# A reordered second-convolution stage, gates on un-normalised tokens, and two LayerNorms made inside layer 0's last tiles

**Profiler page.** The page is one execution under the profiler, slowest core; times in us unless marked ns, Lnnn a source line. Parts: engine busy times, 40 slices in busy tenths (PEclk is TensorE's granted clock), DMA queues, the critical chain, the costliest instruction groups (busy, mean ns, idle before and its releaser), DMA issues.

```text
span 856.6 us, 12356 instructions
## 1 busy us (share of the span) xinstructions
PE 594.1 (69%) x2805; PEld 461.2 (54%) x2805; DVE 598.3 (70%) x1719; ACT 489.2 (57%) x864; POOL 523.0 (61%) x524
## 2 busy tenths in 40 slices
PE   0079992443447999999984897674851699889970
PEld 0055652443435777787763686563640477667750
DVE  7799616889855777777664777674852288889891
ACT  0833215565517897798974566454540377777750
POOL 7344510377777778167777747776346047777775
PEclk9989995555559999999996978887965699999995
DMA  9926679944439999789963355552661614445410
GB/s 208 199 63 167 175 198 301 321 101 144 140 112 293 324 312 322 236 279 320 333 233 87 123 197 177 172 153 88 223 178 50 155 63 132 135 143 153 126 38 12
DMA packets 122580, 153.88 MB, mean 180 GB/s; under 512 B 16340, under 2 KB 90299, under 8 KB 121376
## 3 DMA queue, kind: packets, MB, share of 16 engines
q1 hardware_dynamic: 108352, 124.85, 49.9%
q0 software_dynamic: 13984, 28.46, 10.4%
q10 hardware_dynamic: 192, 0.02, 0.0%
HBM read 80.42 MB, written 70.42 MB: 176 GB/s over the span
## 4 chain that ended last, share of the span: by engine, by line
PE 37%; DVE 22%; issue 11%; ACT 10%; POOL 9%; DMA 6%; SPq 3%; POOLq 0%; DVEq 0%; ACTq 0%
PE banks L1461 9%; PE banks L1463 7%; PE banks L1462 7%; PE banks L1467 6%; POOL slots_scratch L711 4%; POOL rows_back L697 3%; PE banks L1524 3%; DMA tile_rows<-l_rows_scratch 3%; PE banks L1495 2%; PE banks L1494 2%; DVE ln_stats L1054 2%; DMA slots_scratch<-rows_out,slot 2%; DVE l_hidden_lo L1398 2%; DVE l_z_neg L1414 2%; ACT conv_w_hi L782 2%
## 5 line engine op out<-in xcount | busy, mean ns | idle before, releaser
L671 POOL DMA_INDIRECT l_rows_scratch<-rows,slots x128 | 129.1, 1009 | 76.9 <-issue 76.6
L697 POOL DMA_INDIRECT rows_back<-l_y_scratch,y_rows_of_tokens x128 | 136.3, 1065 | 62.6 <-issue 38.4
L747 POOL DMA_INDIRECT out_x<-l_out,rows_rest x80 | 87.0, 1087 | 26.1 <-issue 26.1
L711 POOL DMA_INDIRECT slots_scratch<-rows_out,slot x64 | 63.8, 997 | 55.4 <-ACT rows_out L912 21.3
L850 ACT ACTIVATE hidden<-banks,tile_w 128x512 f32<-128x512 f32 x92 | 63.3, 689 | 24.0 <-PE banks L1463 15.7
L1231 DVE TENSOR_TENSOR tile_x_lo<-banks,tile_x_hi 128x512 fp32r<-128x512 f32 x46 | 31.8, 692 | 57.1 <-ACT tile_x_hi L841 57.1
L1596 PE MATMUL banks<-image_hi,conv_w_sign 128*128 128x512 f32 x144 | 66.0, 458 | 2.6 <-DVE image_lo L1299 2.6
L1398 DVE TENSOR_TENSOR l_hidden_lo<-l_hidden,l_hidden_hi 128x512 fp32r<-128x512 f32 (+1 forms) x96 | 61.0, 636 | 5.5 <-ACT l_hidden_hi L982 5.4
L1596 PE MATMUL banks<-image_lo,conv_w_sign 128*128 128x512 f32 x144 | 63.9, 443 | 0.0
L1254 DVE TENSOR_TENSOR hidden_lo<-hidden,hidden_hi 128x512 fp32r<-128x512 f32 x92 | 62.5, 720 | 0.9 <-ACT hidden_hi L859 0.9
L1000 ACT ACTIVATE l_hidden<-banks,l_biases 128x512 f32<-128x512 f32 (+1 forms) x96 | 59.7, 622 | 4.9 <-PE banks L1463 4.2
(11 more groups left out here) (263 smaller groups left out, 1905.1 us busy)
## 6 DMA issues: line engine op xcount, KB each, us to landing
tile_w<-l_weights_scratch SPq DMA_DIRECT2D x46, 518.0 KB, 5.3
tile_rows<-l_rows_scratch SPq DMA_DIRECT2D x46, 272.0 KB, 6.0
l_y_scratch<-y_rows SPq DMA_DIRECT2D x46, 256.0 KB, 5.2
slots_scratch<-empty_row SPq DMA_DIRECT2D x8, 1290.0 KB, 15.0
l_weights_scratch<-l_w_split SPq DMA_DIRECT2D x16, 512.0 KB, 4.1
l_w_parts<-l_weights_scratch SPq DMA_DIRECT2D x8, 1024.0 KB, 5.7
rows_norm<-slots_scratch SPq DMA_DIRECT2D x8, 640.0 KB, 4.6
conv_w_raw<-in_L_conv_weight SPq DMA_DIRECT2D x4, 1152.0 KB, 16.8
```

What stands on the lines that cost most here:

```text
L671: nc.gpsimd.indirect_dma_start(out=xs, out_offset=bass.IndirectOffsetOnAxis(ap=pos[:, k, b, g:g + 1], axis=0), in_=rowb[:, b, g, :], in_of ...
L697: nc.gpsimd.indirect_dma_start(out=back[:, b % HALF, k, g, :], out_offset=None, in_=ys[0:(h + 1) * TH * N, :], in_offset=bass.IndirectOffs ...
L711: nc.gpsimd.indirect_dma_start(out=slots, out_offset=bass.IndirectOffsetOnAxis(ap=slot[:, p, g:g + 1], axis=0), in_=rows[p][:, g, :], in_o ...
L747: nc.gpsimd.indirect_dma_start(out=out_rows, out_offset=bass.IndirectOffsetOnAxis(ap=rB[q][:, k0 + t, C + 1:C + 2].bitcast(U32), axis=0), ...
```

**Timings so far.**

| what | before |
|---|---|
| median of three runs | 854.62 us (853.29 to 858.36) |
| the profiled execution | 858.45 us, its span 856.6 us |
| TensorE busy | 594.1 us, 69% of the span |
| VectorE busy | 598.3 us, 70% |
| ScalarE busy | 489.2 us, 57% |
| GpSimd busy | 523.0 us, 61% |
| chain of waits | TensorE 37%, VectorE 22%, issue 11%, ScalarE 10%, GpSimd 9%, DMA 6% |

**Computes.**

```python
x = x + L0_conv(_ln_c(x))            # unfold 3x3, einsum, batch norm, PReLU
t = to_tokens(x)
t = t + L0_ffn(_ln_t(t))             # logits = xf @ gate_w + gate_b; top 2 of 8; gelu(xf @ W1 + b1) @ W2 + b2
x = from_tokens(t)
x = x + conv3x3(_ln_c(x), sign(w))
t = to_tokens(x)
t = t + L1_ffn(_ln_t(t))             # logits = x @ gate_w + gate_b; argmax; place among tokens of the same expert,
                                     # dropped beyond C = 1.25 * T / E; relu(buf @ w1 + b1) @ w2 + b2
def _ln_t(v):
    m = mean(v, -1); s = var(v, -1)
    return (v - m) / sqrt(s + eps)
```

**Change tried.**

- The first constants: `constants()` on VectorE runs behind the fourth LayerNorm of the first convolution; five of the eleven zero fills move from GpSimd to ScalarE; the weights' high parts are made in the order in which the weights arrive.
- Gates: the mean over channels is subtracted from the gate weights once. The transposes and the gate then take the tokens as they are, and the logits are multiplied by each token's reciprocal deviation.
- Layer 0's routing: statistics, gate and choice of neighbouring images are ordered anew, and the second half's `y_rows` is made in tile 2.
- The last eight tiles of layer 0 are written out, and in them VectorE adds the gathered results of images 0 and 1 and makes their statistics; ScalarE normalises image 0 there.
- The second convolution: GpSimd issues all gathers ahead of all scatters; the scattered rows have four buffers and two semaphores; the engines' orders within an image are changed.

```diff
+    rows_23 = [sb(f"rows_out{i}", [P, NG, ROW]) for i in (2, 3)]
...
+    xn3 = [sb(f"x_norm3_{i}", [P, NG, C]) for i in range(2)]
...
         for n in range(6):
             tile(n, n // 4, n % 4)
-        with eng.Fori(1, NT0 // 4 - 1) as j:
+        with eng.Fori(1, NT0 // 4 - 2) as j:
             for i in range(2, 6):
                 tile(4 * j + i, j + i // 4, i % 4)
-        for n in range(NT0 - 4, NT0 + 2):
+        for n in range(NT0 - 8, NT0 + 2):
             tile(n, n // 4, n % 4)
+
+    def rows_free(eng, b):
+        if b >= 4:
+            eng.wait_ge(scat[b % 2], 16 * NG * (b // 2 - 1))
...
+            for t in (wmH, wmL):
+                nc.gpsimd.memset(part(t[:]), 0.0).then_inc(zeroed, 1)
+            for t in (xH, xL):
+                nc.gpsimd.memset(part(t[:, :, :, 0:1]), 0.0).then_inc(zeroed, 1)
+                nc.gpsimd.memset(part(t[:, :, :, TP - 1:TP]), 0.0).then_inc(zeroed, 1)
...
             def rows_away(b):
-                p = b % 2
+                p = b % 4
                 if b == 0:
                     pool.wait_ge(slots_filled, 16 * E)
-                else:
-                    pool.wait_ge(scat, 16 * NG * b)
+                if b >= 2:
+                    pool.wait_ge(scat[b % 2], 16 * NG * (b // 2))
+                pool.wait_ge(xn4_ok[0], b + 1)
+                pool.wait_ge(xn4_ok[1], b + 1)
                 pool.wait_ge(rows_ok, b + 1)
                 pool.wait_ge(slot_ok, b + 2)
                 for g in range(NG):
                     nc.gpsimd.indirect_dma_start(
...
-            rows_back(4)
-            rows_back(5)
-            rows_away(0)
-            rows_back(6)
-            rows_away(1)
-            rows_back(7)
-            for b in range(2, NB):
+            for b in range(HALF, NB):
+                rows_back(b)
+            for b in range(NB):
                 rows_away(b)
...
+            for t in (weS, *eS, *eL):
+                flat = t[:].rearrange("p a b c -> p (a b c)" if t is weS else "p b t -> p (b t)")
+                nc.scalar.activation(flat, nought[0:flat.shape[0], 0:1].to_broadcast(flat.shape), ACT.Copy).then_inc(zeroed_act, 1)
             tiles_hi(0)
 
-            act.wait_ge(zeroed, 3)
-            for a, b in PAIRS:
-                act.wait_ge(raw_in[a], 16)
-                nc.scalar.activation(main_w(wmH, a, b), main_raw(a, b), ACT.Copy).then_inc(cwH_ok, 1)
-            for q in range(NS):
-                nc.scalar.activation(edge_w(q), edge_raw(q), ACT.Copy).then_inc(cwH_ok, 1)
+            act.wait_ge(zeroed, 1)
+            act.wait_ge(zeroed_act, 5)
+            for x in HI_ORDER:
+                if x in PAIRS:
+                    act.wait_ge(raw_in[x[0]], 16)
+                    nc.scalar.activation(main_w(wmH, *x), main_raw(*x), ACT.Copy).then_inc(cwH_ok, 1)
+                else:
+                    nc.scalar.activation(edge_w(x), edge_raw(x), ACT.Copy).then_inc(cwH_ok, 1)
...
             for b in range(NB + 1):
-                if b > 0:
-                    by_channels(b - 1)
                 if b < NB:
-                    std(var2, b + 1, 1, std2)
+                    by_channels(b)
                 if b > 0:
                     act.wait_ge(rt_max, b)
                     nc.scalar.activation(dx[:], dx[:], ACT.Exp).then_inc(rt_exp, 1)
                 if b < NB:
+                    std(var2, b + 1, 1, std2)
+                    if b + 2 < NB:
+                        relus(b + 2, b % 2)
                     norm2(b)
-                if b + 2 < NB:
-                    relus(b + 2, b % 2)
...
+                if not before(n, NT0 - 1):
+                    if n == NT0 - 1:
+                        std_3(0)
+                        std_3(1)
+                    if n == NT0:
+                        norm3(0)
+
+            def std_3(b):
+                std(var3, b + 1, 0, std3, lnb3[b % 2])
+
+            def norm3(b):
+                act.wait_ge(shift3, b + 1)
+                if b >= 2:
+                    act.wait_ge(tr3_ok, 2 * (b - 1))
+                for t in range(NG):
+                    i = nc.scalar.activation(xn3[b % 2][:, t, :], X[:, t, b, :], ACT.Identity,
+                                             bias=lnb3[b % 2][:, 8, t:t + 1], scale=lnb3[b % 2][:, 7, t:t + 1])
+                    if t % TPB == TPB - 1:
+                        i.then_inc(xn3_ok, 1)
...
                     conv_copy(b, 0)
+                if has(-1):
+                    chan4(b - 1)
                 if has(1):
                     image_hi(b + 1, 1 - p)
                 if has(-1):
-                    row_copies(b - 1, 1 - p)
-                    norm4(b - 1, 1 - p)
+                    row_copies(b - 1)
+                    norm4(b - 1)
+                for c in range(2 * b, 2 * b + 2):
+                    split_hi(c)
+                if has(2):
+                    std_3(b + 2)
                 if has(0):
                     conv_copy(b, 1)
-                if has(-1):
-                    chan4(b - 1)
                 if has(2):
                     norm3(b + 2)
...
+            image_hi(0, 0)
+            norm3(1)
             act.wait_ge(k_ok, 1)
             act.wait_ge(down_ok, 2 * NT0)
             for q in range(2):
                 act.wait_ge(ys_out[q], 16 * (NT0 // 2))
-            norm3(0)
-            image_hi(0, 0)
-            norm3(1)
             by_images(act, images)
+            exps(NB - 2)
+            chan4(NB - 1)
             std(var4, NB, 1, std4)
-            exps(NB - 2)
-            norm4(NB - 1, (NB - 1) % 2)
-            chan4(NB - 1, bank=2)
-            row_copies(NB - 1, (NB - 1) % 2)
+            norm4(NB - 1)
+            row_copies(NB - 1)
             exps(NB - 1)
...
+            def constants():
+                nc.vector.memset(ones[:], 1.0)
+                nc.vector.memset(mean_of[:], 1.0 / C)
+                nc.vector.memset(carry[:], 0.0).then_inc(slot_ok, 1)
+                ch(nc.vector.memset(scanm[:], 1.0))
+                nc.vector.memset(scanm[:, :, 0:1], 0.0)
...
             dve.wait_ge(x_in[2], 16 * NS * (NG - 3))
             norm1(3)
+            constants()
             with dve.Fori(4, NG) as g:
                 norm1(g)
                 conv_stats(g - 4)
...
+            tt(gw0[:], gw0[:], ps[:, 6, NBR:NBR + E], ALU.subtract)
+            tt(gw1[:], gw1[:], ps[:, 6, NBR + E:NBR + 2 * E], ALU.subtract)
...
-                cr(tt(lg0[:], ps[:, 6, 0:NG * E].rearrange("p (g e) -> p g e", e=E), over_g(gb0[:]), ALU.add))
+                cr(tt(lg0[:], ps[:, 6, 0:NG * E].rearrange("p (g e) -> p g e", e=E), each_g(lnb[:, 7, :]), ALU.mult))
+                cr(tt(lg0[:], lg0[:], over_g(gb0[:]), ALU.add))
...
+            def norm2_var(b):
+                if b:
+                    dve.wait_ge(xn2_ok[1], b)
+                c1.turn(NG + b)
+                norm_var(c1, x1(b), var2)
+
+            def norm2(b):
+                norm_rstd(c1, std2, b + 1)
+                stt(lnb[:, 8, :], lnb[:, 5, :], -1.0, lnb[:, 7, :], ALU.mult, ALU.mult).then_inc(shift2, 1)
+                normalise(lambda t: rowb[:, b, t, 0:C], x1(b), xn2_ok[0], TPB)
+
             add_act(0)
-            for b in range(NB + 1):
-                if b < NB:
-                    c1.turn(NG + b)
-                    dve.wait_ge(x1_ok, b + 1)
-                    norm_stats(c1, lambda t: X[:, t, b, :], var2, std2, b + 1,
-                               meanwhile=(lambda: choose(b - 1)) if b else extras)
-                    stt(lnb[:, 8, :], lnb[:, 5, :], -1.0, lnb[:, 7, :], ALU.mult, ALU.mult).then_inc(shift2, 1)
-                    normalise(lambda t: rowb[:, b, t, 0:C], lambda t: X[:, t, b, :], xn2_ok[0], TPB)
-                else:
-                    choose(NB - 1)
+            dve.wait_ge(x1_ok, 1)
+            norm2_var(0)
+            extras()
+            for b in range(NB):
+                norm2(b)
                 if b + 1 < NB:
                     add_act(b + 1)
+                choose(b)
+                if b == 0:
+                    place0(b)
+                if b + 1 < NB:
+                    dve.wait_ge(x1_ok, b + 2)
+                    norm2_var(b + 1)
                 if b:
-                    place0(b - 1)
-                if b in (HALF, NB):
-                    table(b // HALF - 1)
+                    place0(b)
+                if b == HALF - 1:
+                    table(0)
+                    y_rows(0)
+            table(1)
...
+                if isinstance(n, int) and n >= NT0 - 8:
+                    ahead(n)
+                if isinstance(n, int) and n == 2:
+                    y_rows(1)
...
+            def back_add(b, terms=(0, 1)):
+                dve.wait_ge(back_in[b % 2], images_back(b))
+                for k in terms:
+                    tt(X[:, :, b, :], X[:, :, b, :], back[:, b % HALF, k], ALU.add).then_inc(x2_ok, 1)
+                    dve.wait_ge(x2_ok, 2 * b + k + 1)
+
+            def norm3_var(b):
+                if b >= 2:
```

(129 more changed lines are left out.)

152 lines of the change are left out of this document (56 added, 96 removed).

**Predicted.** The prediction took the start, layer 0's routing and the second convolution to set the time, the last by VectorE's image pace, with GpSimd's floor ending near the same point. Sum: -8 -8 -28 +4 = -40 us, so 815 us, range 799 to 836.

**After the run.** New time over old: 0.9502, so faster.

The changed kernel takes 818.01 us (median of four runs, 807.94 to 818.58), beside 854.91 us for the kernel before, also of four. The ratio is 0.9502, with a 95% interval of 0.9462 to 0.9542. The profiled execution took 818.55 us, its span 816.4 us.

What follows compares the result with a forecast made beforehand.

Steps and rivals of the forecast that it cites:

- third term: Second convolution: images at VectorE's pace let layer 1's rows load begin earlier; 28 us kept of 33, for stalls.
- pace of the images: Second convolution: with four buffers and all gathers first, images run at VectorE's pace, an estimated 17 to 18 us each.
- GpSimd's floor: Second convolution: 64 gathers at 1.07 + 0.30 us and 64 scatters at about 1.3, 170 us, ending near 618.
- The step that failed: Start of second convolution: TensorE idles 11.2 us before its first transposes; two early LayerNorms gain nearly all of it.
- Four buffers and all gathers first: Second convolution: scatters no longer sit between gathers or hold up VectorE; images at 17 to 18 us each.
- The start (8 us): Kernel start: index constants move behind the fourth tile group, zero fills are shared with ScalarE; 8 of 13 us gained.
- The routing (8 us): Layer 0's routing, 134.4 to 258.2 us: transposes start on the raw sum, y-row arithmetic moves to tile 2; 8 us gained.
- The loss in the tiles (4 us): Layer 0's last eight tiles: VectorE's added work there costs about 4 us.
- The rival, 868 us: VectorE stalls on gathers in layer 0's last tiles and on constants, delaying TensorE 15 us: 868 us; chance of slower 0.02.

**Why the prediction was right in its number, and where its steps were not.**

Forecast were 815 us (799 to 836); measured were 818.01. Four terms made the sum: 8 us at the start, 8 us in layer 0's routing, 28 us in the second convolution, and 4 us lost in layer 0's last tiles.

**The main cause.** Of the 40.2 us by which the profiled span fell, 29.5 lie between GpSimd's first gather and the load of layer 1's first rows. Before, GpSimd waited 38.3 us there beyond its own issue; after, 0.9 us. Of these 37.4 us, 7.9 came back: a pause of 4.7 us among the gathers, 2 us of longer instructions, and the 0.3 us of issue where a wait had been. GpSimd's 128 gathers and 64 scatters now fill the stretch. Each costs 1.0 to 1.08 us and 0.3 us of issue. Leaving 32 of the late gathers out of the changed kernel shortened the stretch by another 21.2 us and the kernel from 0.9502 to 0.9272 of before, which shows that this queue is the bound.

**The size of the third term (28 us) was right.** So was the pace of the images, estimated at 17 to 18 us each and measured at 17.8 to 18.0, though it was taken from slices said to show VectorE six to eight tenths busy: two of the slices from 450 to 620 us show four tenths. GpSimd's floor was right in length and not in place. It was counted as 170 us for 64 gathers and 64 scatters, from about 448 us; they took 175.9 us, 4.7 of them the pause. But in the kernel before, the first of these gathers began at 458.4 us, behind 64 others, which puts the floor's end near 629 instead of 618. The forecast then added the last image's scatters, which the floor already holds. The two errors nearly cancel, and that is luck. The images and the floor were held to be tied. In the changed kernel the last slots were made at 606.5 us and their scatters began at 613.7, ending at 623.7, so the queue alone was last.

**The step that failed** was that TensorE's 11.2 us of idle time ahead of the second convolution, closed by two early LayerNorms, is gained. The gap did close, to 1.4 and 0.8 us. But with both LayerNorms put back behind the tiles the kernel took 0.9467 of before, against 0.9502. The gathers of images 0 to 3 were being issued all the while, and the stretch that they began was no longer (264.4 us against 266.2), although image 0's slots came 6.3 us later in it. The gap was TensorE's; the path ran through GpSimd.

**"Four buffers and all gathers first" was one step with two halves, of which one counted.** With the old order of gathers and scatters and four buffers the kernel took 0.9449 of before, no slower than with the new one. With two buffers and the new order it took 0.9748, since images from the third on had to wait until all gathers were out. Both hold beside the new order of the engines. In the kernel before, where GpSimd stood 10.0 us at the first scatter with 32 gathers behind it, the order alone was not tried.

**What filled the 28 us instead of the gap** was GpSimd's waiting for the slots that VectorE makes, and they were late for two reasons. The images came 21.5 us apart, and from image 3 on ScalarE and VectorE stopped for a scatter to free one of two buffers (15.5 us in all for ScalarE). The four buffers, the queue's order and its semaphores put alone into the old kernel ended every stop for a buffer and took 19.3 us from the stretch; the images still came 21.5 us apart, and GpSimd still waited 14.2 us. The gates, the engines' new orders and the early LayerNorms, with the old queue order and two buffers, brought the images to 17.9 us apart and took 19.2 us; ScalarE then stopped 31.0 us for buffers, and GpSimd waited 16.4 us. Both together take 29.5. In both of these runs a scatter waited for the one two images back to land and not for the one just ahead, for which GpSimd had waited 9.5 us before; what that alone gives is open. The new orders and the gates were not taken apart either. Of this second group only the early LayerNorms are known to give nothing that shows, beside the new queue.

**The start (8 us) came out as 4.5 us in the profiled execution.** TensorE's first product began 7.0 us earlier, at 36.8 us against 43.8. The profiled execution then gave part of it back to a lower clock. In three other profiles of kernels with the new start, layer 0's first activation began at 125.2 to 127.0 us, 7.4 to 9.2 us before the old 134.4, so the term was right where the clock was nearly full (0.98 to 1.00 from 60 to 100 us, 0.94 to 0.95 from 100 to 125). In the other two it began at 138.5 and 140.8 us, at 0.87 to 0.88 of the clock from 60 to 100 us and 0.77 to 0.79 from 100 to 125.

**The routing (8 us) gave 10.3 us**, from 120.1 to 109.8 us. All six profiles with the new routing have 109.8 or 109.9 us there. That the y-row arithmetic left the path ahead of the tiles is part of it (2.6 us in the timeline). The rest was not tried apart.

**The loss in the tiles (4 us) was wrong in place, and near in size only by chance.** It was expected in the last eight tiles. What took longer, by 4.9 us, were the tiles before GpSimd's first gather, and in the five other profiles with the same tiles there they took only 1.1 to 2.2 us more. One wait among them is a late load of tile rows, 4.3 us. From the first gather to the last store of layer 0's results, where the last eight tiles lie, 82.3 us passed and 80.2 before, and nothing waited for that: GpSimd was still busy with the gathers ahead.

**The rival, 868 us**, had VectorE stall on gathers inside the last tiles. They had landed by then: those additions show no idle time before them. Its number does not follow from its own terms either: 15 us on 854.6 are 870, and with the 16 us counted for the start and the routing it would have been 854.

**Luck in the sum.** The start gave 3.5 us less than counted in the profiled execution and the routing 2.3 us more, and layer 0's first activation began anywhere from 125.2 to 140.8 us in the six profiles of kernels with the new start. That the total came within 3 us of the forecast owes something to this.

**What to carry to other kernels.**

Where one engine issues every gather and scatter of a stage, count its instructions times their full period (busy and issue) first, and then look for its waits on others. Short of issuing fewer, only those can be gained, and a gap on the engine that does the arithmetic gave nothing here while that queue ran through it. If two changes shorten the same queue's waits, each alone can show most of the gain (here 19.3 and 19.2 us, and 29.5 together), so neither "this part alone" nor "all but this part" gives its share. Buffers must match the order of issue: here moving the gathers ahead was harmless with four (266.2 us for the stretch, 267.8 in the old order), and with two it lengthened the stretch from 276.5 to 291.4 us.

**What the runs showed of the hardware that was not expected.**

**VectorE's constants were slow because of what GpSimd did beside them.** I counted 13 us for them and the bias copies behind them. The constants took 10.7 of these, from 5.8 to 16.5 us; at their new place they took 5.2 us, from 57.0 to 62.2. In the kernel before, GpSimd was filling 128 x 3072 tiles with zeros at the same time; in the kernel after, it was idle until 57.7 us, and beside its next instruction VectorE was slow again. The timelines of VectorE and GpSimd before, then of VectorE and GpSimd after:

```profile
5.81 3.21 DVE L1035 CAST float_cols<-int_cols 128x384 f32<-128x384 int32 x1 [4.48 <-POOL int_tiles L606]
8.93 2.71 DVE L1036 CAST expert_consts<-int_experts 128x40 f32<-128x40 int32 x1
```

```profile
6.14 2.66 POOL L627 MEMSET conv_w_hi<- 128x3072 f32 x1
8.74 2.87 POOL L627 MEMSET conv_w_lo<- 128x3072 f32 x1
```

```profile
56.97 0.35 DVE L1064 CAST float_cols<-int_cols 128x384 f32<-128x384 int32 x1
57.23 0.18 DVE L1065 CAST expert_consts<-int_experts 128x40 f32<-128x40 int32 x1
...
57.80 2.21 DVE L1069 TENSOR_SCALAR quarter_of_same_row<-float_cols,float_parts 128x128 f32<-128x128 f32 x1
```

```profile
57.72 2.21 POOL L674 TENSOR_TENSOR x_lo<-x_norm,x_hi 128x1024 fp32r<-128x1024 f32 x1 [2.79 <-ACT x_hi L789]
```

A cast of 128 x 40 took 2.71 us beside a fill and 0.18 us without one, and both slow casts end within 0.3 us of the end of a fill. The 128 x 128 tensor_scalar at 57.8 us took 2.21 us, as long as the GpSimd instruction beside it, and the one before it 0.29 us. The Trainium skill, page "SBUF — State Buffer", section "Who interferes with whom", says that a VectorE instruction in a mode of two ports, which a cast or a tensor_scalar can enter, and a GpSimd instruction exclude each other for their whole length. The trace agrees.

**The granted clock in the first convolution differs between executions of the same code.** TensorE was busy for all of the 40 us from 60 to 100 us in every profile. The windows of that stretch (us, then busy time of each engine, granted clock, DMA share, GB/s) in the kernel before, the kernel after, and the one with the norms after the tiles:

```profile
60.00:100.00 40.00, 40.00 (x132) 23.81 (x130) 36.90 (x113) 11.26 (x19) 20.47 (x15) 1.00 0.67 166
```

```profile
60.00:100.00 40.00, 40.00 (x115) 23.87 (x114) 28.62 (x102) 9.92 (x15) 16.20 (x12) 0.89 0.64 160
```

```profile
60.00:100.00 40.00, 40.00 (x130) 24.05 (x129) 30.81 (x102) 10.61 (x16) 18.08 (x14) 0.99 0.67 169
```

The last two have the same code there; one was granted 0.89 of the clock and the other 0.99, with 115 and 130 products. Two levels, 1.2 and 2.4 GHz, are mixed in such a mean.

**A long run of gathers has one gap.** In the four profiles with all 128 gathers in a row, GpSimd paused 1.5 to 4.7 us some 157 to 161 us after the first one, where no other pause without a wait reaches 1 us, and the profile shows nothing that it waited for. In the changed kernel:

```profile
520.28 0.99 POOL L714 DMA_INDIRECT rows_back<-l_y_scratch,y_rows_of_tokens  x1 [4.65 <-issue]
```

It is the 114th indirect DMA of the stretch in all four. Where half of the late gathers were left out, so that 96 stand in a row, the 114th is a scatter, and 1.7 us of pause lie ahead of it too. In the three kernels with scatters placed between the gathers it is not there. What it is stays open.
